# Feed-forward layers 2 and 3 of a Perceiver block by Strassen's seven quadrant products

### Which function is being tuned?

```python
def _L0_ffn_ref(classifier_input, W1, b1, W2, b2, W3, b3):
    x = classifier_input
    x = jax.nn.relu(jnp.einsum('bpd,hd->bph', x, W1) + b1)
    x = jax.nn.relu(jnp.einsum('bpd,hd->bph', x, W2) + b2)
    out = jnp.einsum('bpd,od->bpo', x, W3) + b3
    return out
...
x = x + _L0_ffn_ref(_layernorm(x, axis=-1), L0_ffn_W1, ...)
```

### What does the change do?

Layers 2 and 3 take output rows, inputs and tokens in halves each: W is A11, A12, A21, A22 and the input B11, B12, B21, B22. Instead of eight products of quadrants, seven are made of sums of quadrants (Winograd's form of Strassen's scheme). For each of 8 (layer 2) and 4 (layer 3) pairs of 128-row chunks, seven products of 24 matmuls of 512 columns run, each into a bank of its own. VectorE makes four sums of weights for each pair, and adds the products; the input forms T1 to T4 are made by the layer before, T1 to T4 of layer 3 are staged in DRAM (`t_s`) and read back, and x moves to DRAM (`x_s`) and back, in the space that this needs. Layer 1 keeps its products, but takes output chunks i and i + 8 together, to form the differences at once. The loops of the three layers are now unrolled. Semaphores of earlier stages are merged (`row_mv`, `d_ld`), to free some for this. The core:

```diff
-        def hidden_pe(e, name, sh, sl):
...
-        def hidden_act(e, name, bias, dst):
...
-        def hidden_dve(e, name, dsth, dstl):
...
-        def out_pe(e):
...
-        def out_act(e):
...
-        def out_dve(e):
...
-        def out_sp(e):
...
+        SPOT1 = {"B11": 0, "T1": 16, "T2": 32, "B21": 48, "T3": 96, "B22": 112, "T4": 128}
+        SPOT2 = {"B11": 64, "B21": 80, "B22": 154, "T1": 0, "T2": 16, "T3": 32, "T4": 48}
...
+        STAGED = ("T1", "T2", "T3", "T4")
...
+        PRODUCTS = [("A11", "B11"), ("S1", "T1"), ("S2", "T2"), ("A12", "B21"), ("S3", "T3"), ("S4", "B22"), ("A22", "T4")]
+        SOURCE = [rawA11, rawS, rawS, rawA12, rawA21, rawS, rawA22]
...
+        x_s = nc.dram_tensor("x_s", (P, KC, TOK), F32, kind="Internal").ap()
+        t_s = nc.dram_tensor("t_s", (4, 2, 7, P, HALF), F16, kind="Internal").ap()
...
+        HOME = {"B11": bank(3), "B22": bank(1), "B21": bank(6), "T1": tB, "T2": tD, "T3": bank(5), "T4": bank(6)}
+        def f1_pe(e):
+            for i in range(8):
+                if i == 0:
+                    gemm_pe_ln(e, "f1", 2)
+                    continue
+                for q in range(2):
+                    if q == 0 and i > 1:
+                        e.wait_ge(f_low, 7 * (i - 1))
+                    e.wait_ge(w_rdy, F1U + 2 * i + q + 1)
+                    unit_mm(e, q, bank(4 * (i % 2) + 2 * q, 2), xnh, xnl, 0, range(8), True, True, True)
+        def ffn_pe(e):
+            def room(M, p):
+                if M == 0:
+                    e.wait_ge(f_low, 49 if p < 4 else 56)
+                elif p == 0:
+                    e.wait_ge(p1_cp, M)
+                elif M <= 8:
+                    m = M - 1
+                    if p in (1, 3):
+                        e.wait_ge(f_dif, 32 + 4 * m + F_DIF[{1: "T2", 3: "T1"}[p]])
+                    elif p in (2, 4):
+                        e.wait_ge(f_sum, 7 * m + F_SUM[{2: "U2", 4: "U3"}[p]])
+                    else:
+                        e.wait_ge(f_low, 56 + 7 * m + F_LOW[{5: "T3", 6: "T4"}[p]])
                 else:
-                    gemm_pe(e, name, m, par, sh, sl)
-            pairs(e, H, chunk, peel=1)
-        def hidden_act(e, name, bias, dst):
-            def chunk(m, par, i, last):
-                split_next(e, "hi", name, m, par, i)
-                e.wait_ge(w_used, used(name, m))
-                e.wait_ge(acc_rd, m + (ACC0[name] + 1))
-                e.activation(rb[par], bank(2 * par, 2), ACT.Relu, bias=bias[:, bass.ds(m, 1)],
-                             scale=1.0 / W_SCALE).then_inc(f_r, 1)
-                e.wait_ge(f_r, m + (FB[name] + 1))
-                e.activation(chunk_of(dst, m), rb[par], ACT.Copy).then_inc(f_hi, 1)
-            pairs(e, H, chunk)
-        def hidden_dve(e, name, dsth, dstl):
-            def chunk(m, par, i, last):
-                split_next(e, "lo", name, m, par, i)
-                e.wait_ge(f_hi, m + (FB[name] + 1))
-                e.tensor_tensor(chunk_of(dstl, m), rb[par], chunk_of(dsth, m), ALU.subtract).then_inc(acc_rd, 1)
-            pairs(e, H, chunk)
-        def out_pe(e):
-            def chunk(m, par, i, last):
-                if isinstance(m, int) and m == 0:
-                    gemm_pe_first(e, "f3", "f2", h2h, h2l)
+                    m = M - 9
+                    if p in (2, 4):
+                        e.wait_ge(g_sum, 3 * m + {2: 1, 4: 3}[p])
+                    else:
+                        e.wait_ge(g_out, 4 * m + {3: 1, 1: 2, 5: 3, 6: 4}[p])
+            def operand(M, name, k):
+                if M == 0 and k == 7:
+                    e.wait_ge(f_low, 49 + H_LOW[name])
+                if M == 8 and k == 0 and name in STAGED:
+                    e.wait_ge(t_mv[STAGED.index(name)], 32 * 8)
+                if M == 8 and k == 7:
+                    e.wait_ge(f_low, 105 + F_LOW[name])
+            for M in range(12):
+                forms = F1 if M < 8 else F2
+                for p, (_, name) in enumerate(PRODUCTS):
+                    s = (7 * M + p) % 2
+                    e.wait_ge(w_rdy, done(M, p))
+                    room(M, p)
+                    for k in range(8):
+                        operand(M, name, k)
+                        for a, (w, x) in enumerate(((whi, 0), (whi, 1), (wlo, 0))):
+                            mm = e.matmul(bank(p), w[:, s, k * P:(k + 1) * P], forms[name][x][:, k, :],
+                                          start=(k == 0 and a == 0), stop=(k == 7 and a == 2))
+                    mm.then_inc(w_used, 1)
+        def product_hi(e, M, p):
+            n = 7 * M + p
+            name = PRODUCTS[p][0]
+            if name in RAW:
+                e.wait_ge(raw_ld[name], 16 * (M + 1))
+            else:
+                e.wait_ge(s_add, 4 * M + int(name[1]))
+            e.wait_ge(w_used, P0 + n - 1)
+            e.activation(whi[:, n % 2, :], SOURCE[p], ACT.Copy, scale=W_SCALE).then_inc(w_hi, 1)
+        def product_lo(e, M, p):
+            n = 7 * M + p
+            e.wait_ge(w_hi, done(M, p))
+            e.scalar_tensor_tensor(out=wlo[:, n % 2, :], in0=SOURCE[p], scalar=W_SCALE, in1=whi[:, n % 2, :],
+                                   op0=ALU.mult, op1=ALU.subtract).then_inc(w_rdy, 1)
+        def weight_sum(e, M, n):
+            if n == 1:
+                e.wait_ge(raw_ld["A21"], 16 * (M + 1))
+                e.wait_ge(raw_ld["A22"], 16 * (M + 1))
+                e.tensor_tensor(rawS, rawA21, rawA22, ALU.add).then_inc(s_add, 1)
+            elif n == 2:
+                e.wait_ge(s_add, 4 * M + 1)
+                e.tensor_tensor(rawS, rawS, rawA11, ALU.subtract).then_inc(s_add, 1)
+            elif n == 3:
+                e.tensor_tensor(rawA21, rawA11, rawA21, ALU.subtract).then_inc(s_add, 1)
+            else:
+                e.wait_ge(raw_ld["A12"], 16 * (M + 1))
+                e.wait_ge(s_add, 4 * M + 2)
+                e.tensor_tensor(rawS, rawA12, rawS, ALU.subtract).then_inc(s_add, 1)
...
+        def ffn_act(e):
...
+            for M in range(12):
+                prev = M - 1 if 0 < M < 9 else None
+                if M:
+                    product_hi(e, M, 1)
+                    product_hi(e, M, 2)
+                first_product(M)
+                product_hi(e, M, 3)
+                if prev is not None:
+                    relu(prev, "C21", bank(6), 6, 8 + prev)
+                    hi(prev, "B21")
+                product_hi(e, M, 4)
+                if prev is not None:
+                    hi(prev, "T4")
+                product_hi(e, M, 5)
+                if M > 7:
+                    bias_x(M)
+                if M < 8:
+                    relu(M, "C11", bank(3), 3, M)
+                    hi(M, "B11")
+                product_hi(e, M, 6)
+                if M < 8:
+                    relu(M, "C22", bank(1), 1, 8 + M)
+                    if M == 0:
+                        e.wait_ge(xs_st, 16)
+                    hi(M, "B22")
+                if M < 11:
+                    product_hi(e, M + 1, 0)
+                if M < 8:
+                    relu(M, "C12", tA, 5, M)
+                    hi(M, "T3")
+                    hi(M, "T1")
+                    hi(M, "T2")
+        def ffn_dve(e):
...
+            def low(m, name):
+                e.wait_ge(f_hi, 56 + 7 * m + F_HI[name])
+                if name in STAGED and m < 7:
+                    t = STAGED.index(name)
+                    hi, dst = stage[t][:, 0:HALF], stage[t][:, HALF:TOK]
+                else:
+                    hi, dst = (f[:, m, :] for f in F2[name])
+                e.tensor_tensor(dst, HOME[name], hi, ALU.subtract).then_inc(f_low, 1)
...
+            for M in range(12):
+                prev = M - 1 if 0 < M < 9 else None
+                if M:
+                    product_lo(e, M, 1)
+                    weight_sum(e, M, 2)
+                if prev is not None:
+                    low(prev, "T1")
+                if M > 8:
+                    output(M - 1, 1, 0, -1.0, 6)
+                if M:
+                    product_lo(e, M, 2)
+                weight_sum(e, M, 3)
+                weight_sum(e, M, 4)
+                if prev is not None:
+                    low(prev, "T2")
+                product_lo(e, M, 3)
+                if prev is not None:
+                    e.wait_ge(w_used, done(prev, 6))
+                    add(prev, "U3", bank(6), tC, bank(6), ALU.subtract)
+                    low(prev, "T3")
+                product_lo(e, M, 4)
+                if prev is not None:
+                    low(prev, "B21")
+                    difference(prev, bank(6), tD, bank(6))
+                e.wait_ge(w_used, done(M, 2))
+                if M < 8:
+                    add(M, "P1", tB, bank(2), tA)
+                else:
+                    sum3(M, "P1", u2, 2, q1)
+                    sum3(M, "U2", u4, 1, u2)
+                product_lo(e, M, 5)
+                if prev is not None:
+                    low(prev, "T4")
+                if M < 8:
```

(244 more changed lines are left out.)

122 lines of the change are left out of this document (78 added, 44 removed).

### What does the profiler show before the change?

How to read it: one execution, slowest core, us unless ns; L and a number is a source line. 1 busy time by engine, 2 the same in 40 slices (tenths; PEclk the granted TensorE clock), 3 DMA queues, 4 the chain that set the end, 5 groups by cost and what they waited for, 6 DMA issues and landing times.

```text
span 2614.7 us, 39976 instructions
## 1 busy us (share of the span) xinstructions
PE 2499.4 (96%) x15441; PEld 1199.5 (46%) x15441; DVE 1307.3 (50%) x1577; ACT 953.3 (36%) x1237; POOL 849.7 (32%) x465
## 2 busy tenths in 40 slices
PE   6999997699999999889999999999989999999999
PEld 2333332355555544445544445554444444444444
DVE  5666667677777611267666667772142221111111
ACT  4222221566666511144345545651133221121111
POOL 4777776566667300010039126540020000000000
PEclk9999998899999999989999999999989999999999
DMA  3111112555555431111131116662101111111121
GB/s 141 35 52 51 34 59 72 129 117 119 118 113 115 81 129 48 42 36 46 46 61 41 56 46 122 126 127 65 49 25 56 48 50 55 48 48 56 49 72 64
DMA packets 275814, 186.18 MB, mean 71 GB/s; under 512 B 240544, under 2 KB 244640, under 8 KB 275616
## 3 DMA queue, kind: packets, MB, share of 16 engines
q1 hardware_dynamic: 257760, 181.84, 26.5%
q0 software_dynamic: 1088, 2.16, 0.5%
q10 hardware_dynamic: 16896, 1.18, 0.4%
HBM read 128.39 MB, written 6.42 MB: 52 GB/s over the span
## 4 chain that ended last, share of the span: by engine, by line
PE 76%; POOL 7%; issue 7%; DVE 5%; ACT 3%; DMA 0%; ACTq 0%; SPq 0%; POOLq 0%; DVEq 0%
PE ps L177 56%; PE ps L914 6%; PE ps L899 6%; POOL arena L698 5%; PE ps L1259 3%; PE ps L883 2%; PE ps L929 2%; DVE arena L652 1%; POOL wlo L163 1%; DVE arena L1248 1%; POOL arena L691 1%; PE ps L300 1%; PE ps L537 0%; PE ps L309 0%; DMA arena<-xT 0%
## 5 line engine op out<-in xcount | busy, mean ns | idle before, releaser
L177 PE MATMUL ps<-arena,whi 128*128 128x512 f16 x5120 | 1326.9, 382 | 31.6 <-DVE arena L375 17.0
L177 PEld LDWEIGHTS ps<-arena,whi 128*128 128x128 f16 x5120 | 494.5, 98 | 668.2 <-issue 74.7
L177 PE MATMUL ps<-arena,wlo 128*128 128x512 f16 x2560 | 767.2, 381 | 0.0
L167 DVE SCALAR_TENSOR_TENSOR wlo<-wst,whi 128x1024 f16<-128x1024 f32 x112 | 139.4, 1245 | 618.8 <-ACT whi L136 618.8
L177 PEld LDWEIGHTS ps<-arena,wlo 128*128 128x128 f16 x2560 | 251.7, 98 | 305.9 <-issue 6.7
L136 ACT ACTIVATE whi<-wst 128x1024 f16<-128x1024 f32 x112 | 118.2, 1056 | 719.3 <-PE ps L177 717.4
L652 DVE TENSOR_TENSOR arena<-ps,arena 128x1024 f32<-128x1024 f32 x192 | 221.3, 1216 | 88.6 <-PE ps L579 88.5
L698 POOL TENSOR_TENSOR arena<-arena 128x1024 f32<-128x1024 f32 x96 | 226.0, 2376 | 114.3 <-DVE arena L652 114.3
L899 PE MATMUL ps<-arena 128*128 128x512 f16 x768 | 185.4, 386 | 4.3 <-DVE arena L803 4.3
L1248 DVE SCALAR_TENSOR_TENSOR arena<-ps,vecs_sb,arena 128x960 f32<-128x960 f32 x144 | 165.2, 1147 | 23.7 <-ACT arena L1233 15.7
L914 PE MATMUL ps<-arena 128*128 128x512 f16 x768 | 176.0, 379 | 0.0
(11 more groups left out here) (139 smaller groups left out, 2447.5 us busy)
## 6 DMA issues: line engine op xcount, KB each, us to landing
wst<-wstream SPq DMA_DIRECT2D x160, 512.0 KB, 3.6
arena<-ctx SPq DMA_DIRECT2D x32, 512.0 KB, 4.0
arena<-abstream SPq DMA_DIRECT2D x16, 384.0 KB, 4.5
arena<-xT SPq DMA_DIRECT2D x8, 512.0 KB, 6.6
arena<-xT SPq DMA_DIRECT2D x1, 4096.0 KB, 12.3
out<-arena SPq DMA_DIRECT2D x8, 512.0 KB, 3.0
arena<-abstream SPq DMA_DIRECT2D x16, 192.0 KB, 2.4
arena<-wk SPq DMA_DIRECT2D x6, 512.0 KB, 7.5
```

The lines of the kernel that those rows point to most:

```text
L167: e.scalar_tensor_tensor(out=wlo[:, s, :], in0=wst[:, s, :], scalar=W_SCALE, in1=whi[:, s, :], op0=ALU.mult, op1=ALU.subtract).then_inc(w_ ...
L177: mm = e.matmul(dst[:, c * HALF:(c + 1) * HALF], w, x[:, k0 + k, c * HALF:(c + 1) * HALF], start=(first and k == ks[0] and a == 0), stop=( ...
```

### How fast was the old version?

| what | value |
|---|---|
| median time | 2611.76 us |
| the profiled execution's own time | 2616.54 us |
| its span, first to last instruction | 2614.7 us |
| TensorE busy over the span | 2499.4 us (96%) |
| VectorE busy | 1307.3 us (50%) |
| ScalarE busy | 953.3 us (36%) |
| mean granted TensorE clock (1 is full speed) | 0.980 |
| traffic of DRAM | 128.39 MB read, 6.42 MB written |

### What happened to the run time?

Faster: a run takes 2.5% less time than it did.

The changed kernel takes 2546.43 us (median of four runs, 2544.86 to 2552.10) beside 2611.27 us for the kernel before (four runs): 64.8 us less, a ratio of 0.9754 with a 95% interval of 0.9733 to 0.9774. The prediction was 2553 us.

What follows compares the result with a forecast made beforehand. TensorE was taken to bound the kernel, so matmuls removed are time removed: 2611.8 - 61.9 (matmuls) - 3.5 (stall between layers) - 2 (tail) + 6 (stalls at turns) + 3 (late weights) = 2553 us, range 2543 to 2580.

Steps and rivals of the forecast that it cites:

- 288 matmuls fewer: Layers 2 and 3: 2016 matmuls in place of 2304, on a TensorE that is always busy, save 61.9 us.
- The tail: End of the kernel: storing half a chunk behind one VectorE operation, not a whole one behind two, saves about 2 us.
- The wait of 3.5 us: Between layers: a 3.5 us stall should go, as only the last block of a form waits for it.
- layer 1 hardly changes: Layer 1: its time was expected to stay about the same, with no term in the sum.
- The stalls of 0.7 us at eight turns, 6 us in all: Layer 2, between pairs: a VectorE and ScalarE chain of about 10.4 us against two products, 10.3 us, adds 6 us.
- Layer 3's first weights 3 us late: Before layer 3: 5.5 MB of staged forms share a queue with two weight loads, adding about 3 us.

### Why was the prediction right, and where it was not?

The main cause is the one forecast: TensorE has no gap in layers 2 and 3, before or after, so 288 matmuls fewer, at 0.216 us each, take away 62.2 us of the measured 64.8 (2611.27 to 2546.43 us). With an eighth product's matmuls put back into the changed kernel, and all its sums, forms and transfers kept, it took 2608.87 us, 62.4 us more, and its feed-forward part 670.2 us for 607.2. The Trainium skill ("TensorE: Matmul & The Clock Gate", Part 1, "Wait — 56ns, not 53.3ns?") has 215.7 ns from start to start for back-to-back matmuls of 512 columns at the full clock; the trace agrees, with 5.18 us for 24, or 215.8 ns.

- **The tail.** It was put at 2 us shorter, with one operation ahead of the last store in place of two. From TensorE's last matmul to the end it is 5.5 us before (2609.20 to 2614.7) and 3.1 us after (2547.17 to 2550.3), 2.4 us. The two operations were one of ScalarE (1.1 us) and one of VectorE (1.2 us), and not both VectorE's; the one that is left takes VectorE 0.7 us.
- **The wait of 3.5 us.** The step failed in its place: it was called a stall between layers that the forms' last block would hide. It lies in layer 1, where two chunks end together and the third waits for the first one's PSUM banks to be released, and "layer 1 hardly changes" was wrong with it. The ReLU had read these banks by 1961.24 us, but the semaphore that frees them is raised behind VectorE's lo half, at 1963.85; raising it behind the ReLU was not tried. Taking output chunks i and i + 8 as a group of four banks, with the other four for the next group, leaves 1.2 us of the wait, which is for a split. In the kernel before with other banks for two chunks of layer 1, the wait was 1.2 us as well. That is worth 2.4 us, where the sum had 3.5, and 2.7 us more in an execution in which the granted clock fell to 0.50 behind it.
- **The stalls of 0.7 us at eight turns, 6 us in all.** They did not come: TensorE waits 0.0 us in layers 2 and 3. The chain from the sixth product to the next pair's second split was the right one and its length was off by 0.9 us, 9.5 us where 10.4 were reckoned, against 10.36 that TensorE takes for two products. The stall did not follow from the forecast's own figures either: 10.4 against its 10.3 leaves 0.1 us a turn, and no reason was given for 0.7. The whole durations of the eleven operations that stand on the chain are 9.8 us, so some 0.6 us of the 10.4 is work that is not on it. As the terms were not listed, which it was stays open; three ScalarE operations of 0.6 us run beside VectorE there. The other 0.3 us is the overlap less the hand-overs: on VectorE an operation of 0.69 us is followed by the next after 0.60 us and one of 1.22 after 1.14. The Trainium skill ("Perfetto Trace Analysis", "Optimizing Scalar/DVE Operations") says that a part of an instruction's profiled latency overlaps the next instruction; the trace agrees, with these 0.08 to 0.09 us. With 2.8 us of extra additions in that chain, TensorE waited at exactly these eight turns, 1.8 to 1.9 us each, so the margin there is about 0.9 us.
- **Layer 3's first weights 3 us late.** They were not late, by 0.5 us. The contention was real: the queue's share was 94% for 28 us, and the last weight load took 7.6 us, where the median is 3.3. What the term left out was the slack: at the turns before, that load had landed 5.1 to 5.3 us ahead of the weight sum that needs it. Here 0.5 us of that was left, and the sum started with no wait.
- **The range.** The 9 us of stalls that stayed away are the larger part of why the time ended below 2553 us: without them the forecast's own sum is 2544 us. The measured 2546.4 lies 2 us above that, and only 3 us inside the fast end of the range, 2543 us.

Within the profiled executions the feed-forward part fell by 70.5 us, from 677.7 to 607.2. That is 62.2 for the matmuls, 2.4 for the tail, 2.4 for the wait, 2.7 for the clock's fall behind it and 0.9 for a shorter stretch at 0.50 at the start of the part; the last two also come and go without the change: with the merged semaphores alone in the kernel before, the clock did not fall behind the same wait. The difference of the medians has an interval of about 59 to 70 us by the ratio, too wide to tell these smaller terms. The whole span fell by only 64.4 us. The earlier stages, whose work is unchanged, ended 6 us later in that execution of the changed kernel. The merged semaphores alone do not do that: with only these, the kernel before took 2612.5 us beside 2613.49, a ratio of 0.9996 (0.9981 to 1.0011). The part begins between 1934 and 1943 us in six traces, and at 1936.70 and 1934.17 us in the two variants of the changed kernel, so this is the scatter of single executions; what makes a single one late was not settled.

### What carries over to other kernels?

Where TensorE shows no idle time over a whole layer, an algorithm with fewer matmuls pays for each of them, as long as every product's operands are ready before the product ahead of it ends; check that at the tightest turn, and not by the engines' shares, since VectorE at 66% had only 0.9 us of room there. Write out a chain operation by operation, leave out what runs beside it, and take the distance from start to start in the trace, not the durations. A transfer that takes longer is late only once its slack is used up, so reckon the slack as well. Before a wait is given to a layer's boundary, look up its time in the timeline: what removed most of the wait for PSUM was another pair of banks, which the kernel had free without the rest of the change.

### What did the runs show of the hardware?

Behind the same wait of 3.5 us, with TensorE idle, the granted clock fell to 0.50 (the level of 1.2 GHz) in one execution, where it was 0.50 from 1964 to 1968 us and 0.81 in the next 4 us, and stayed at 1.00 in another. Behind the layer norm's wait of 3.9 to 4.7 us each of the six traces begins the part at 0.50. In the feed-forward part waits of 1.2 us (four traces) and of 1.8 to 1.9 us (eight in one trace) left it at 1.00, with TensorE busy without a gap between them. Ahead of the part that did not hold: in the changed kernel's trace, two waits of 1.3 and 1.7 us with 0.6 us of work between them were followed by a clock of 0.50 from 1933 to 1936 us.

Four VectorE additions of 512 columns, of which the second to the fourth wait for a semaphore of the one just ahead, took 2.80 us up to the start of the next operation. Those three started 0.72 to 0.74 us behind the one ahead, where operations that did not wait for it started 0.60 to 0.61 us behind. Both inputs of the four lie in SBUF, where the operations 0.60 us apart read PSUM too, and the wait was not tried alone; so that the wait makes the difference is argued and not shown.
